# A shifted 3x3 convolution over a group norm, 201 MB in and 201 MB out: another distance between stores and loads in the DMA queue, another start, another order of the pairs of blocks

**Trace summary.** How to read it: one execution, slowest core, us unless ns; L and a number is a source line. 1 busy time by engine, 2 the same in 40 slices (tenths; PEclk the granted TensorE clock), 3 DMA queues, 4 the chain that set the end, 5 groups by cost and what they waited for, 6 DMA issues and landing times.

```text
span 1010.7 us, 9224 instructions
## 1 busy us (share of the span) xinstructions
PE 805.2 (80%) x2146; PEld 385.5 (38%) x2146; DVE 828.5 (82%) x550; ACT 661.5 (65%) x555; POOL 385.8 (38%) x348
## 2 busy tenths in 40 slices
PE   0999989878887888798987788789797898797910
PEld 0544444333433443344433334334343343343410
DVE  7459899989898997987979988894988959787695
ACT  7478787475767658767467756666667576564751
POOL 0304346351382533233056373542734126250432
PEclk9998998999899898988998899989899899999955
DMA  8996999999999999999999999999999999999967
GB/s 362 428 377 264 426 424 415 386 406 404 418 420 393 418 403 409 422 376 417 402 414 406 399 416 397 407 396 389 401 415 409 410 415 430 425 420 421 411 272 332
DMA packets 27822, 403.10 MB, mean 399 GB/s; under 512 B 3216, under 2 KB 3216, under 8 KB 3216
## 3 DMA queue, kind: packets, MB, share of 16 engines
q1 hardware_dynamic: 27792, 402.71, 97.2%
HBM read 201.38 MB, written 201.33 MB: 398 GB/s over the span
## 4 chain that ended last, share of the span: by engine, by line
DMA 58%; PE 15%; DVE 14%; POOL 5%; ACT 3%; issue 2%; SPq 1%; DVEq 1%; ACTq 1%; POOLq 0%
DMA out_dram<-xs 49%; PE sum_ps L278 13%; DMA xs<-x_dram 9%; DVE xs L666 3%; DVE xs L669 3%; DVE xs L672 3%; DVE smooth L662 2%; POOL small L242 2%; DVE smooth L657 2%; POOL small L246 1%; ACT frame L397 1%; POOL small L249 1%; ACT unused L456 1%; SPq L192 1%; POOL small L255 1%
## 5 line engine op out<-in xcount | busy, mean ns | idle before, releaser
L278 PE MATMUL sum_ps<-xs,bands 128*128 128x512 f32 x992 | 489.5, 651 | 41.6 <-DMA xs<-x_dram 41.6
L456 ACT ACTIVATE unused<-xs,small 128x4096 bf16 (+1 forms) x94 | 348.6, 3709 | 16.7 <-ACT small L446 7.1
L397 ACT ACTIVATE frame<-xs,small (+1 forms) x96 | 223.3, 2326 | 170.2 <-DVE smooth L662 167.5
L278 PEld LDWEIGHTS sum_ps<-xs,bands 128*128 128x128 f32 x992 | 201.6, 208 | 292.9 <-issue 251.0
L278 PE MATMUL sum_ps<-xs,halves 128*128 128x512 f32 x496 | 241.9, 644 | 56.1 <-DMA xs<-x_dram 56.1
L242 POOL TENSOR_TENSOR small<-small 128x3 f32<-128x3 f32 x32 | 53.1, 1660 | 587.8 <-ACT small L464 587.8
L657 DVE SCALAR_TENSOR_TENSOR smooth<-frame,xs 128x612 f32 (+5 forms) x96 | 163.6, 1704 | 81.5 <-ACT frame L407 67.1
L666 DVE SCALAR_TENSOR_TENSOR xs<-smooth,small,xs 128x612 f32 (+5 forms) x96 | 163.6, 1704 | 70.3 <-POOL small L255 68.1
L278 PEld LDWEIGHTS sum_ps<-xs,halves 128*128 128x128 f32 x496 | 100.2, 207 | 195.7 <-issue 119.8
L662 DVE SCALAR_TENSOR_TENSOR smooth<-frame,xs,smooth 128x612 f32<-128x612 f32 (+5 forms) x96 | 163.5, 1704 | 8.2 <-DVE smooth L657 5.0
L669 DVE SCALAR_TENSOR_TENSOR xs<-smooth,small,xs 128x594 f32 (+9 forms) x96 | 159.8, 1665 | 3.4
(11 more groups left out here) (128 smaller groups left out, 271.1 us busy)
## 6 DMA issues: line engine op xcount, KB each, us to landing
xs<-x_dram SPq DMA_DIRECT2D x96, 2048.0 KB, 11.1
out_dram<-xs SPq DMA_DIRECT2D x96, 2048.0 KB, 15.7
smooth<-offset_dram SPq DMA_DIRECT2D x1, 48.0 KB, 4.9
```

Of the source, the lines that this page charges most:

```text
L278: last = nc.tensor.matmul(sum_ps[:, :], (FIRST, SAME, SECOND)[i], slot_px(n, c * BANK, (c + 1) * BANK), start=(i == 0 and c == 0), stop=(i ...
L397: nc.scalar.activation(frame[:, bass.ds(b, rows * PITCH)].rearrange("p (r c) -> p r c", c=PITCH)[:, :, LEFT:LEFT + W], xs[:, bass.ds(a, ro ...
L456: nc.scalar.activation(unused[:, :], xs[:, bass.ds(n % SLOTS * PIX, PIX)], ACT.Square, bias=neg_mean[:, i:i + 1], accum_out=squares[:, i:i ...
```

**Old kernel.**

- median of 3 runs: 1012.44 us (1002.7 to 1017.2)
- the profiled execution: 1012.83 us, span 1010.7 us
- mean granted TensorE clock: 0.897
- PE busy: 805.2 us, 80%
- VectorE (DVE) busy: 828.5 us, 82%
- ScalarE (ACT) busy: 661.5 us, 65%
- GpSimd (POOL) busy: 385.8 us, 38%
- DMA: 403.10 MB, mean 399 GB/s, 97.2% of 16 engines' span in the main queue

**Computes.**

```python
# x: (16, 768, 64, 64) float32; offset: (48, 2) float32
def _gn(v, G=32, eps=1e-5):
    B_, C_, H_, W_ = v.shape
    g = v.reshape(B_, G, C_ // G, H_, W_)
    m = jnp.mean(g, axis=(2, 3, 4), keepdims=True)
    s = jnp.var(g, axis=(2, 3, 4), keepdims=True)
    return ((g - m) / jnp.sqrt(s + eps)).reshape(v.shape)

def _displace(x, offset):            # 48 positions of 16 channels each
    off_px = offset * SCALE          # SCALE = 64; positions are multiples of 16 px, -48..48, plus noise
    off_int = jnp.round(off_px)
    sub = off_px - off_int
    # every channel is shifted by (dy, dx), zero outside the image
    shifted = x[:, ch, iyc, ixc] * mask
    # 3x3 kernel exp(-(kx*kx + ky*ky) / (2 * 0.5 * 0.5)), normalised, one for each position
    return lax.conv_general_dilated(shifted, kern_c[:, None], (1, 1), 'SAME', feature_group_count=C)

out = x + _displace(_gn(x), offset)
```

**Modification.** There are three parts. The schedule of the loads: the six-tile pattern that tells which loads stand behind which store is kept for the first six tiles and is another from then on, with the rest of the loads brought up in order. The order of the pairs of blocks: the eight pairs hold other blocks (13 moves beside 3, 14 beside 10, 12 beside 15) and stand in another order. The first unit: the sum over the last tile of the second unit (tile 5) is made by ScalarE, with one small matmul behind it, in place of eight matmuls of TensorE; the matmuls of tile 3 are split around the variances of the first unit, five before and three behind; and ScalarE fills the frame of tile 2 after one square of the second unit and not after two.

```diff
--- before.py
+++ after.py
@@ -43,7 +43,7 @@
 
 
 
-    PAIRS = [(9, 11), (5, 0), (10, 2), (7, 13), (8, 1), (6, 4), (12, 14), (3, 15)]
+    PAIRS = [(9, 4), (3, 13), (5, 0), (7, 2), (10, 14), (8, 1), (6, 11), (12, 15)]
     ORDER = [(block, half) for pair in PAIRS for half in range(HALVES) for block in pair]
 
     x_tiles = x.rearrange("j t c b h w -> j t (c b) (h w)")
@@ -80,7 +80,7 @@
 
         bands = sb("bands", [P, 2 * BIND, IMAGES])
         halves = sb("halves", [P, 2, BIND, IMAGES])
-        small = sb("small", [P, 53])
+        small = sb("small", [P, 54])
         zeros = small[:, 0:1]
         eps = small[:, 1:2]
         power = small[:, 2:5]
@@ -97,6 +97,8 @@
         own_sum = small[:, 48:49]
         mean_64 = small[:, 49:51]
         spread = small[:, 51:53]
+
+        last_sum = small[:, 53:54]
         col_w = col_flat.rearrange("p (u k) -> p u k", k=3)
         side_w = xs[:, SLOTS * PIX:SLOTS * PIX + 2 * TILES].rearrange("p (n k) -> p n k", k=2)
         base_w = sb("base_w", [P, POSITIONS, 3])
@@ -140,6 +142,7 @@
         vector_sum_ready = sem("vector_sum_ready")
         vector_own_ready = sem("vector_own_ready")
         own_ps_ready = sem("own_ps_ready")
+        last_sum_ready = sem("last_sum_ready")
         mean_64_ready = sem("mean_64_ready")
         spread_ready = sem("spread_ready")
         selectors_ready = sem("selectors_ready")
@@ -200,14 +203,20 @@
                 load(n)
 
 
-
-            AGAIN = [(), (0, 1), (), (2,), (3,), (4, 5)]
+            EARLY = [(), (0, 1), (), (2,), (3,), (4, 5)]
+            AGAIN = [(-1,), (0,), (1,), (), (2, 3), (4,)]
+            next_load = SLOTS
             for n in range(TILES):
                 store(n)
-                for i in AGAIN[n % len(AGAIN)]:
-                    m = n - n % len(AGAIN) + i + SLOTS
-                    if m < TILES:
-                        load(m)
+                for i in (EARLY if n < len(EARLY) else AGAIN)[n % len(EARLY)]:
+                    m = n - n % len(EARLY) + i + SLOTS
+
+                    if next_load <= m < TILES:
+                        for k in range(next_load, m + 1):
+                            load(k)
+                        next_load = m + 1
+            for k in range(next_load, TILES):
+                load(k)
             for s in range(SLOTS):
                 sp.wait_ge(stored[s], 16 * len(range(s, TILES, SLOTS)))
 
@@ -267,19 +276,24 @@
             SECOND, ALL, FIRST = by_band[:, 0:P], by_band[:, HALF:HALF + P], by_band[:, P:2 * P]
             OF_FIRST, SAME, OF_SECOND = by_half[:, 0:P], by_half[:, HALF:HALF + P], by_half[:, P:2 * P]
 
-            def sums(u, tiles):
+            def sums(u, tiles, chunks=range(CHUNKS)):
 
                 if u >= 2 and 0 in tiles:
                     pe.wait_ge(mean_sum_ready, u - 1)
                 for i in tiles:
                     n = u * UT + i
                     pe.wait_ge(loaded[n % SLOTS], 16 * (n // SLOTS + 1))
-                    for c in range(CHUNKS):
+                    for c in chunks:
                         last = nc.tensor.matmul(sum_ps[:, :], (FIRST, SAME, SECOND)[i],
                                                 slot_px(n, c * BANK, (c + 1) * BANK),
                                                 start=(i == 0 and c == 0), stop=(i == UT - 1 and c == CHUNKS - 1))
                     if i == UT - 1:
                         last.then_inc(sums_ready, 1)
+
+            def last_sums():
+
+                pe.wait_ge(last_sum_ready, 1)
+                nc.tensor.matmul(sum_ps[:, 0:1], SECOND, last_sum, start=False, stop=True).then_inc(sums_ready, 1)
 
             def means(u):
                 pe.wait_ge(mean_sum_ready, u)
@@ -342,9 +356,11 @@
 
                 if not u:
 
-                    sums(u + 1, range(1))
+                    sums(u + 1, range(1), range(5))
                     first_variances()
-                    sums(u + 1, range(1, UT))
+                    sums(u + 1, range(1), range(5, CHUNKS))
+                    sums(u + 1, range(1, UT - 1))
+                    last_sums()
                     means(u + 1)
                 elif u + 1 < UNITS:
 
@@ -432,6 +448,12 @@
                 act.wait_ge(fill_mean_ready, 1)
                 act.wait_ge(mean_64_ready, 1)
 
+            def sum_last():
+                n = 2 * UT - 1
+                act.wait_ge(loaded[n], 16)
+                act.wait_ge(squares_ready, UT)
+                nc.scalar.activation(unused[:, :], slot_px(n), ACT.Copy, accum_out=last_sum).then_inc(last_sum_ready, 1)
+
             def first_spread(i):
                 nc.scalar.activation(spread[:, i:i + 1], own_mean[:, i:i + 1], ACT.Square, scale=-64.0,
                                      bias=mean_64[:, i:i + 1]).then_inc(spread_ready, 1)
@@ -475,6 +497,19 @@
 
                     sum_means(u + 1)
                 variances(u, first)
+                if first:
+
+                    sum_last()
+                    fill_frame(u, 1)
+                    sum_means(u + 1)
+                    means(u + 1)
+                    act.wait_ge(last_sum_ready, 1)
+                    square(u + 1, 0)
+                    fill_frame(u, 2)
+                    means_to_fill(u + 1)
+                    square(u + 1, 1)
+                    square(u + 1, 2)
+                    return
                 if near_end:
 
                     fill_frame(u, 1)
```

**After the run.** New time over old: 0.9685, so faster.

The kernel after the change takes 978.99 us (median of 4 runs, 977.76 to 979.77) against 1011.52 us before (1002.7 to 1017.2): a ratio of 0.9685, 95% interval 0.9613 to 0.9757. It is 32.5 us faster.

What follows compares the result with a forecast made beforehand. The prediction took DMA transfers as the bound: 1012.4 us less 5 for the hole at the start and 6 for a better steady rate gave about 1001 us, with a range of 987 to 1014.

Steps and rivals of the forecast that it cites:

- What bounds the kernel: Whole kernel: DMA bounds it, share 1.00 at 412 and 405 GB/s; only holes or a better rate move the end.
- The rate in the steady part: Steady part: two or more transfers queued when an awaited store lands may keep the rate nearer its upper values; 6 us.
- The start: At 70 to 85 us, about 8 us of transfer missing; store 2 may leave up to 7 us earlier; counted 5 us.
- The order of the pairs: Steady part: the lighter second pair lets VectorE catch up, worth about nothing with the DMA share at 1.00.
- The end: Last loads keep almost their place, last pair as heavy as before; the last 25 to 50 us stay.
- The strongest way to a slower time: Loads stand one store later, VectorE misses a store's turn, queue idles 1 to 2 us per block pair; 1022 us.

**Why the prediction was wrong: the mechanism was named and sized at a quarter.**

The forecast was 1001 us with a range of 987 to 1014, and the time is 979 us. The main cause of the gain is the order of loads and stores in the one DMA queue. With the old order most loads were issued when only one transfer was left ahead of them. From the landing ahead of it to its own (its service) such a load took 5.60 us on average, where an undisturbed transfer of 2 MB took 4.87 us. With the new order alone the kernel took 989.1 us against 1011.2 us, which is 22 of the 32.5 us; and with all computing taken out, loads and stores alone took 982.2 us in the old order and 947.6 us in the new.

- **What bounds the kernel (right).** The forecast took the transfers as the bound and said that only holes or a better rate could move the end. The kernel with the old order and no computing at all took 982 us in one run, against 1012 us with it: the queue alone makes up nearly the whole time.
- **The rate in the steady part (wrong in size; this step failed).** The forecast said that only one transfer is left in the queue when the awaited store lands, and that two or more may keep the rate nearer its upper values. That was the mechanism. It then put this term at 6 us, on the ground that the DMA share was 1.00 and gave no sign of a drain. The measured gain of this part is 22 us (1011.2 to 989.1 us with the new order alone). The share cannot show this loss: it counts the time in which packets are under way, and it reads 1.00 at 409 GB/s and 1.01 at 431 GB/s in the two kernels without computing. What shows it is the rate. The steady windows stood at a mean of 409 GB/s while the best slices of the same page stood at 428 to 430, and 5% of 900 us would have been a bound of 45 us on the term, and not the one per cent that was taken. The landing times show it too: 50 loads at 5.60 us, 0.73 us over 4.87, are 36.5 us before any change is made. Not all of it came back, as other transfers became slower: the mean service of all went from 5.14 to 4.99 us.
- **How the loss looks in packets.** In the trace of before, the packets under way have a median of 0.611 us in every transfer. In a slow load (issued 301.73 us, served 306.54 to 312.80 us) the same median stands, but the upper 5% took about 1.34 us and more, and the rate fell to 295 GB/s in 308 to 310 us. So the queue is not empty; some packets take two to three times as long, and the share counts them as busy.
- **One transfer by itself.** Before, a store issued into an empty queue landed after 6.26 us, the one behind it, issued as it landed, after 7.33 us, and a transfer in a full stream is served in 4.87 us; so 1.4 to 2.5 us of a lone transfer do not show in the stream. The Trainium skill, "DMA: Bandwidth & Descriptors", section "Anatomy of one DMA — SWDGE (gpsimd) path", gives a transfer that GpSimd issues about 2.0 us of fixed cost and its bytes over 436e3 per us on top; by that page a transfer of 2,097,152 bytes is an estimated 6.8 us by itself. The trace agrees with it on SyncE's queue too, as 6.26 and 7.33 us lie on either side.
- **Depth, or a load behind a load? (from the traces)** The lead of a transfer is the time from its issue to the start of its service; 4.8 us of lead is one transfer ahead. Of the loads with a lead under 5.1 us before, those behind another load took 5.86 us (24) and those behind a store 5.36 us (26). All 27 loads behind a load had a lead under 7 us before, so there the two cannot be told apart. But the 28 loads behind a store with a lead over 7 us took 4.95 us, and after the change 13 loads still stand behind a load, with a longer lead, and take 4.91 us. So reading twice in a row is not what costs; the short lead is.
- **The start (right in mechanism, low in size).** The forecast counted 5 us of a hole of about 8 us in the transfers, between 70 and 85 us, because the store of the third tile could leave up to 7 us earlier. With the new first unit alone that store left at 69.4 us in place of 81.6 us, 12.2 us earlier, and the window of 75 to 80 us rose from 0 to 433 GB/s. The time fell by 9.5 us by the medians, or 7 us by the ratio (0.9929, 0.9886 to 0.9973). The forecast had the eight matmuls that go at about 4 us, though the piece that it read, 15.55 us for the matmuls of two tiles, gives 7.8 us for one; the trace has 7.03 us. One square of 3.7 us comes on top. Nor did it count what the empty queue cost beside the idle time of 5.8 us before the store: this store and the next took 6.26 and 7.33 us in place of 4.87. In the run with the new first unit alone the fourth tile's store landed 9.3 us earlier.
- **The order of the pairs (right).** The forecast gave it about nothing. Alone it measured 1.0037 of the time before (0.9994 to 1.008), and with the old order put back in the changed kernel the time was 979.2 us against 979.0 us. Alone it took 10% of VectorE's work out of the window from 100 to 300 us, and the rate there stayed at 412 GB/s.
- **The end (right).** The forecast left the last 25 to 50 us as they were. The last 40 MB took 113 us after and 111 us before, and the share falls to about 0.50 there in both, behind VectorE.
- **The strongest way to a slower time (did not happen).** It was feared that later loads would make the sums late, so that VectorE misses a store's turn and the queue idles. The queue did wait more for VectorE at its stores (430 us in place of 167 us), yet it never ran empty between 100 and 930 us: every transfer that landed there had been issued at least 3 us before the one ahead of it landed. The late stores were not free, though. Of the 81 loads with a lead over 5.1 us after the change, nine stood behind a store that had itself been issued with a lead under 7 us; all nine were slow, 5.96 us on average, while the other 72 took 4.86 us and one of them was over 5.1 us.

What stays open: nearly all the slow loads that are left in the changed kernel stand behind late stores in the trace, but no run was made to show that the late stores are the cause. The same holds with the new order of loads alone, where 12 loads behind such a store took 6.04 us and 70 others 4.86 us; one of the 12, issued at 380.70 us, 0.4 us behind a late store, had a lead of 8.4 us and took 6.80 us. Without computing, no store is late in the new order, and the loads with a long lead take 4.86 us. So a lead over 5.1 us is not all that a load needs. Nor do the runs tell what in the chip makes a load slow when little stands ready ahead of it.

**What to carry to other kernels.**

Put at least two transfers between a store and the load that waits for it in the same queue: here, at 2 MB each, having only one transfer ahead cost a load 0.7 us on 4.9, and mending this was worth 22 us of 1011. Do not size a DMA term from the share of busy time; compare the rate of the steady part with the best slices of the same page, and look at landings, since the time between one landing and the next shows which transfers are slow. Reordering work to even out an engine that the queue does not wait for brought nothing here, though it moved 10% of VectorE's work out of a window.

**What the runs showed of the hardware that was not expected.**

- A load of 2 MB issued less than 5.1 us before its turn took 5.60 us on average in place of 4.87 us with computing (50 loads) and 5.50 us without (48 loads), with a DMA share of 1.00 in the windows of 200 us. Stores were never issued so late in the two kernels with the old order, so nothing is known for them there. With the new order stores with a short lead were hardly slow: 6 took 5.07 us in the changed kernel, 9 took 4.91 us with the new order of loads alone, and 10 took 4.87 us in the changed kernel with the old order of the pairs.
- One queue that carries loads and stores by turns held 431 GB/s over 600 us when nothing computed, and the full kernel came to 428 in its best windows of 200 us, with TensorE, VectorE and ScalarE busy for 0.87, 0.85 and 0.68 of the first of them. That is 3 GB/s less; its worst window stood at 414, and the mean of the four was 423.
